# An eight-core, four-layer image kernel: block-by-block opening of layer 2, another order of GpSimd's work in the attention layers, one product for the mixing matrix, and 32 instead of 33 mixing columns in layer 0

## The edit

The first piece of layer 2's group norm holds four images instead of eight, and the stores and the loads of the first blocks follow piece by piece and block by block; the later block loads are split into 32 and 8 rows. In layer 0 GpSimd's b form starts once the modes are ready (`t_ready`), in layer 1 once the group norm is done; its two subtractions for the bf16 parts move into and behind the steps j, ScalarE's spectrum copies move ahead of all three parts in layer 0 and of two in layer 1, and VectorE takes j = 2 and 3 of layer 0 as a whole. The eight products for the mixing matrix become one behind a sum on VectorE. Layer 0 mixes 16 column pairs and leaves out the single 33rd column, whose weights are zero there. In the last round of each attention layer GpSimd's additions of the third round come behind the power of the fourth, ScalarE scales five of the eight images and VectorE three. The diff leaves out declarations of semaphores and lines in which only the running number of the column pairs changes.

```diff
@@ -255,6 +255,7 @@
         CENTRE = even(ZERO + 390)
+        PIECES = ((0, 4), (4, 8), (8, 16), (16, 24), (24, 32))
@@ -389,7 +390,7 @@
             elif k >= 1:
-                dve.wait_ge(S["x_done"], 5 * k)
+                dve.wait_ge(S["x_done"], 3 * k)
@@ -399,13 +400,19 @@
                 link(nc.vector.reciprocal(sb[:, DV:DV + 32], sb[:, RS:RS + 32]), dve, "dve")
-                groups = [[0, NI], [1, 32]]
-                link(nc.vector.tensor_tensor(at(CENTRE, [[32, NI], [1, 32]]), at(BI, [[1, NI], [0, 32]]), at(DV, groups), mult), dve, "dve")
-                link(nc.vector.tensor_tensor(at(CENTRE, [[32, NI], [1, 32]]), at(MN, groups), at(CENTRE, [[32, NI], [1, 32]]), sub), dve, "dve")
-                img, pad, grp = [[128, 8], [4, 32], [1, 4]], [[NP_, 8], [4, 32], [1, 4]], [[0, 8], [1, 32], [0, 4]]
-                for q in range(4):
-                    o, x = XP + HALO + 8 * NP_ * q, XR + 1024 * q
-                    link(nc.vector.tensor_tensor(at(o, pad), at(x, img), at(CENTRE + 256 * q, [[32, 8], [1, 32], [0, 4]]), sub), dve, "dve")
...
+                def centre(n0, n1):
+                    c, groups = [[32, n1 - n0], [1, 32]], [[0, n1 - n0], [1, 32]]
+                    link(nc.vector.tensor_tensor(at(CENTRE + 32 * n0, c), at(BI + n0, [[1, n1 - n0], [0, 32]]), at(DV, groups), mult), dve, "dve")
+                    link(nc.vector.tensor_tensor(at(CENTRE + 32 * n0, c), at(MN, groups), at(CENTRE + 32 * n0, c), sub), dve, "dve")
...
+                for n0, n1 in PIECES:
+                    if n0 < 8:
+                        centre(n0, 4 if n0 == 0 else NI)
+                    m = n1 - n0
+                    o, x = XP + HALO + NP_ * n0, XR + 128 * n0
+                    img, pad, grp = [[128, m], [4, 32], [1, 4]], [[NP_, m], [4, 32], [1, 4]], [[0, m], [1, 32], [0, 4]]
+                    link(nc.vector.tensor_tensor(at(o, pad), at(x, img), at(CENTRE + 32 * n0, [[32, m], [1, 32], [0, 4]]), sub), dve, "dve")
@@ -433,8 +440,9 @@
-        ZOWN = 2
+        ZOWN = (4, 2)
         NKP = 17
+        KP_COUNT, KP_BASE = (NKP - 1, NKP), (0, NKP - 1, 2 * NKP - 1)
@@ -485,15 +493,23 @@
         def _(sp):
-            def load_blocks(u):
...
-                sp.wait_ge(S["xp2_stored"], 48 if u < 2 else 96)
+            def load_blocks(u, b0=0, b1=NB):
...
+                if b0 == 0:
+                    sp.wait_ge(S["xp2_stored"], 16 * (2 + (u + 1 if u < 2 else len(PIECES))))
+                if u == 0:
+                    for block_ in range(b0, b1):
+                        for shift in range(3):
+                            src = bass.AP(tensor=scratch_x2, offset=block_ * RB * (NI * NP_ + 2) + shift, ap=[[NI * NP_ + 2, RX], [1, BLK]])
+                            sp.dma_start(at_part(x_rows, block_ * BLK + RX * shift * x_rows.shape[1], [[1, BLK]], RX), src).then_inc(S[f"first_blocks{block_ // 2}"], 16)
+                    return
...
                 for shift in range(3):
-                    src = bass.AP(tensor=scratch_x2, offset=BLK * u + shift, ap=[[NI * NP_ + 2, RX], [RB * (NI * NP_ + 2), NB], [1, BLK]])
-                    sp.dma_start(at_part(x_rows, (u % 2) * NB * BLK + RX * shift * x_rows.shape[1], [[BLK, NB], [1, BLK]], RX), src).then_inc(S[f"blocks_loaded{u % 2}"], 16)
+                    for row, rows in ((0, 32), (32, 8)):
+                        src = bass.AP(tensor=scratch_x2, offset=BLK * u + shift + row * (NI * NP_ + 2), ap=[[NI * NP_ + 2, rows], [RB * (NI * NP_ + 2), NB], [1, BLK]])
+                        sp.dma_start(at_part(x_rows, (u % 2) * NB * BLK + (RX * shift + row) * x_rows.shape[1], [[BLK, NB], [1, BLK]], rows), src).then_inc(S[f"blocks_loaded{u % 2}"], 16)
@@ -530,16 +546,17 @@
                                      at(PARTS[i], [[NQ // 2, 3], [1, w]], 32 * g, 32 * g + 32)).then_inc(S["parts_moved"], 16)
-                sp.wait_ge(S["xb_ready"], 4 * (L + 1))
-                sp.dma_start(scratch_xb.ap().rearrange("n f y -> f n y"), at(XB, [[KY, NI], [1, KY]], 0, 99)).then_inc(S["xb_stored"], 16)
+                    if i == 0:
+                        sp.wait_ge(S["xb_ready"], 4 * (L + 1))
+                        sp.dma_start(scratch_xb.ap().rearrange("n f y -> f n y"), at(XB, [[KY, NI], [1, KY]], 0, 99)).then_inc(S["xb_stored"], 16)
                 sp.wait_ge(S["xb_stored"], 16 * (L + 1))
-                for kp in range(NKP):
-                    k = L * NKP + kp
+                for kp in range(KP_COUNT[L]):
+                    k = KP_BASE[L] + kp
@@ -562,12 +579,14 @@
                 sp.dma_start(flat, at(ZERO, [[1, n]], 0, rows * pitch // n)).then_inc(S["xp2_stored"], 16)
-            for q in range(4):
-                sp.wait_ge(S["xp2_raw"], q + 1)
-                lo, hi = 8 * NP_ * q + (2 if q else 0), 8 * NP_ * (q + 1) + 2
+            for i, (n0, n1) in enumerate(PIECES):
+                sp.wait_ge(S["xp2_raw"], i + 1)
+                lo, hi = NP_ * n0 + (2 if i else 0), NP_ * n1 + 2
                 sp.dma_start(scratch_x2.ap()[2 * HALO:2 * HALO + H, lo:hi], at(XP + lo, [[1, hi - lo]])).then_inc(S["xp2_stored"], 16)
-                if q == 0:
-                    load_blocks(0)
+                if i == 0:
+                    load_blocks(0, 0, 2)
+                elif i == 1:
+                    load_blocks(0, 2, NB)
                      load_blocks(1)
@@ -674,6 +693,10 @@
                 gp.wait_ge(S["v_terms"], L + 1)
+                if L == 0:
+                    gp.wait_ge(S["t_ready"], 1)
+                else:
+                    gp.wait_ge(S["xn_ready"], 4 * (L + 1))
@@ -688,24 +711,26 @@
                 part = lambda i: sb[:, PARTS[i]:PARTS[i] + 3 * n // 2].bitcast(bf16)
-                gp.wait_ge(S["hi_ready"], L + 1)
-                nc.gpsimd.tensor_tensor(f, f, part(0), sub).then_inc(S["r1_ready"], 1)
-                gp.wait_ge(S["mid_ready"], L + 1)
-                nc.gpsimd.tensor_tensor(f, f, part(1), sub).then_inc(S["r2_ready"], 1)
...
                 gp.wait_ge(S["t_ready"], L + 1)
-                for j in range(ZOWN, KJ):
+                for j in range(ZOWN[L], KJ):
+                    if j == (6, 2)[L]:
+                        gp.wait_ge(S["hi_ready"], L + 1)
+                        nc.gpsimd.tensor_tensor(f, f, part(0), sub).then_inc(S["r1_ready"], 1)
...
-                for kp in range(NKP):
+                gp.wait_ge(S["mid_ready"], L + 1)
+                nc.gpsimd.tensor_tensor(f, f, part(1), sub).then_inc(S["r2_ready"], 1)
...
+                if L == 0:
+                    gp.wait_ge(S["z_used"], KJ)
+                    nc.gpsimd.memset(at(SY + 32, [[66, NI], [33, 2]]), 0.0).then_inc(S["sy_cleared"], 1)
+                for kp in range(KP_COUNT[L]):
...
                     for c in range(8):
-                        k = (L * NKP + kp) * 8 + c
+                        k = (KP_BASE[L] + kp) * 8 + c
@@ -742,14 +767,16 @@
                         q = second_round(i - 1)
-                        for k in (2 * q, 2 * q + 1)[:2 if q < NU // 2 - 1 else 1]:
+                        if q == 2:
+                            continue
+                        for k in (2 * q, 2 * q + 1) if q < 3 else (4, 5):
...
-            gp.wait_ge(S["x_done"], 10)
+            gp.wait_ge(S["x_done"], 6)
@@ -799,30 +826,35 @@
-                act.wait_ge(S["b_form"], L + 1)
+                if L:
+                    act.wait_ge(S["b_form"], L + 1)
...
                 part = lambda i: sb[:, PARTS[i]:PARTS[i] + 3 * NQ // 2].bitcast(bf16)
-                nc.scalar.activation(part(0), f, ACT.Copy).then_inc(S["hi_ready"], 1)
+                if L:
+                    nc.scalar.activation(part(0), f, ACT.Copy).then_inc(S["hi_ready"], 1)
+                for u in range(4):
+                    act.wait_ge(S["xb_psum"], L * 4 + u + 1)
+                    nc.scalar.activation(sb[0:99, XB + 512 * u:XB + 512 * u + 512], bank[2 + u % 2][0:99, :], ACT.Copy).then_inc(S["xb_ready"], 1)
+                if L == 0:
+                    act.wait_ge(S["b_form"], 1)
+                    nc.scalar.activation(part(0), f, ACT.Copy).then_inc(S["hi_ready"], 1)
...
                 nc.scalar.activation(part(2), f, ACT.Copy).then_inc(S["lo_ready"], 1)
-                for u in range(4):
-                    act.wait_ge(S["xb_psum"], L * 4 + u + 1)
-                    nc.scalar.activation(sb[0:99, XB + 512 * u:XB + 512 * u + 512], bank[2 + u % 2][0:99, :], ACT.Copy).then_inc(S["xb_ready"], 1)
@@ -877,9 +909,10 @@
                         act.wait_ge(S["out_factors"], NU // 2 * L + q + 1)
-                        for k in (2 * q, 2 * q + 1):
+                        units = ((2 * q, 4), (2 * q + 1, 4)) if q < NU // 2 - 1 else ((2 * q + 1, 1), (2 * q, 4))
+                        for k, images in units:
                             f = 8 * (q % 2) + 4 * (k % 2)
-                            for n in range(4):
+                            for n in range(images):
@@ -1008,8 +1041,8 @@
                     for f, tf in enumerate((2 * KJ, 3 * KJ, 0)):
```

(52 more changed lines are left out.)

## The computation

```python
x = x + L0(gn(x))        # x: (2, 32, 128, 128)
x = x + L1(gn(x))
x = x + L2(gn(x))
x = x + L3(gn(x))

# L0 and L1, for the 32 images t of a batch and 32 heads h
xn = inorm(xa)
k, q = fno(xn, wK, 64 x 64), fno(xn, wQ, 64 x 64)   # low modes of an FFT times weights, plus a pointwise skip
v = fno(xn, wV, 128 x 128)
p = softmax(q k^T / 64)                             # (h, t, s)
a = inorm(fno(p v, wP, 128 x 128) + xa)             # wP: 32 columns of modes in layer 0, 33 in layer 1
m = fno(gelu(fno(inorm(a), wM0)), wM1)              # each fno with an inorm of its spectral part
out = inorm(m) + a

# L2
y = repeat(x + bias, 2, 2)
y = leaky_relu(conv(y, up_filter), 0.2) * sqrt(2)
out = conv(y, dn_filter)[::2, ::2]
```

## Where the time went without the edit

| What | Value |
|---|---|
| Time, median of 3 runs | 955.52 us (952.43 to 956.8) |
| Profiled execution: its own time / span of its slowest core | 953.74 us / 952.0 us |
| Spans of the eight cores | 939.7 to 952.0 us |
| Busy: TensorE products / VectorE / GpSimd / ScalarE | 757.3 (80%) / 560.0 (59%) / 359.3 (38%) / 257.1 us (27%) |
| Chain that ended last, by engine | TensorE 61%, VectorE 19%, GpSimd 7%, ScalarE 5%, issue 3%, DMA 3% |
| Mixing products on VectorE, L1460 | 272 instructions, 126.5 us |

### Its profile

How to read it: one execution, slowest core, us unless ns; L and a number is a source line. 1 busy time by engine, 2 the same in 40 slices (tenths; PEclk the granted TensorE clock), 3 DMA queues, 4 the chain that set the end, 5 groups by cost and what they waited for, 6 DMA issues and landing times.

```text
span 952.0 us, 20677 instructions; the slowest of 8 cores (939.7 to 952.0 us)
## 1 busy us (share of the span) xinstructions
PE 757.3 (80%) x8412; PEld 543.4 (57%) x8412; DVE 560.0 (59%) x1575; ACT 257.1 (27%) x627; POOL 359.3 (38%) x501
## 2 busy tenths in 40 slices
PE   0676999999985278699999998208999999577896
PEld 0653766698874264376669887203344444357794
DVE  3896589657587687758957669571111211463462
ACT  0321022234655322002223575501211111041110
POOL 6784288626345863438854645510000000100000
PEclk9999799989885587889989996558999999889898
DMA  7653011110000056201100000037379970048501
GB/s 207 158 85 77 3 46 47 47 54 2 2 1 1 22 115 94 60 9 46 49 14 2 2 2 1 0 100 204 97 130 139 156 152 1 1 90 173 107 13 30
DMA packets 84619, 60.46 MB, mean 64 GB/s; under 512 B 49128, under 2 KB 69772, under 8 KB 84396
## 3 DMA queue, kind: packets, MB, share of 16 engines
q1 hardware_dynamic: 84525, 59.14, 29.2%
HBM read 47.30 MB, written 8.86 MB: 59 GB/s over the span
## 4 chain that ended last, share of the span: by engine, by line
PE 61%; DVE 19%; POOL 7%; ACT 5%; issue 3%; DMA 3%; SPq 1%; DVEq 0%; POOLq 0%
PE bank L1202 8%; PE bank L1090 6%; PE bank L1220 5%; PE bank L1057 5%; PE bank L1284 3%; PE bank L1035 3%; PE bank L1159 3%; PE bank L1069 3%; PE bank L1302 3%; DVE columns L1409 2%; PE bank L1207 2%; POOL columns L613 2%; PE bank L1118 2%; DVE low_columns L394 2%; ACT columns L884 2%
## 5 line engine op out<-in xcount | busy, mean ns | idle before, releaser
L711 POOL TENSOR_TENSOR columns<-columns 128x128 f32<-128x128 f32 (+1 forms) x272 | 121.5, 449 | 76.7 <-DVE columns L1460 75.2
L1460 DVE TENSOR_TENSOR columns<-bank,columns 128x384 f32<-128x384 f32 (+1 forms) x272 | 126.5, 536 | 17.7 <-PE bank L1057 17.7
L1671 DVE SCALAR_TENSOR_TENSOR columns<-bank,columns 128x512 f32<-128x512 f32 x40 | 26.1, 688 | 129.1 <-ACT columns L898 129.1
L613 POOL TENSOR_TENSOR columns<-columns 128x132 f32<-128x132 f32 (+4 forms) x70 | 56.4, 805 | 100.3 <-DVE columns L1510 89.7
L1202 PE MATMUL bank<-x_rows,up_mats 120*128 120x512 f32 x160 | 76.1, 619 | 20.2 <-DMA x_rows<-scratch_x 20.2
L768 POOL MEMSET columns<- 128x4160 f32 x1 | 3.6, 3565 | 190.7 <-DVE low_columns L1676 190.7
L338 PE MATMUL bank<-low_columns 128*128 128x8 f32 (+2 forms) x72 | 15.1, 330 | 71.1 <-DVE low_columns L394 58.4
L1057 PE MATMUL bank<-columns,low_columns 96*128 96x384 bf16 (+1 forms) x272 | 64.5, 336 | 6.0 <-DVE columns L1460 2.0
L723 POOL TENSOR_TENSOR low_columns<-low_columns 128x8 f32<-128x8 f32 (+1 forms) x32 | 64.0, 2005 | 9.2 <-DVE low_columns L367 7.3
L1202 PEld LDWEIGHTS bank<-x_rows,up_mats 120*128 120x128 f32 x160 | 29.3, 193 | 61.5 <-issue 61.3
L1090 PE MATMUL bank<-columns 128*32 128x128 f32 (+1 forms) x1632 | 59.6, 281 | 0.4 <-POOL columns L711 0.3
(11 more groups left out here) (212 smaller groups left out, 1517.8 us busy)
## 6 DMA issues: line engine op xcount, KB each, us to landing
x_rows<-scratch_x SPq DMA_DIRECT2D x24, 418.8 KB
columns<-in_w3r SPq DMA_DIRECT2D x14, 520.0 KB, 11.9
columns<-in_w3i SPq DMA_DIRECT2D x14, 520.0 KB, 17.0
columns<-scratch_xb SPq DMA_DIRECT2D x32, 192.0 KB
scratch_xn<-columns SPq DMA_DIRECT2D x8, 512.0 KB, 3.8
columns<-scratch_xn SPq DMA_DIRECT2D x8, 512.0 KB, 11.2
low_columns<-in_x SPq DMA_DIRECT2D x4, 512.0 KB, 7.8
columns<-columns SPq DMA_DIRECT2D x18, 108.0 KB, 2.3
```

The costliest lines, as they stand in the source:

```text
L613: link(nc.gpsimd.tensor_tensor(o, a, b_, op), gp, "pool")
L711: nc.gpsimd.tensor_tensor(form(1), form(0), form(1), add).then_inc(S["comb_ready"], 1)
L1460: v.tensor_tensor(sb[:, o:o + n], bank[(0, 1, 2, 7)[c % 4]][:, 0:n], sb[:, x:x + n], mult).then_inc(S["bx_ready"], 1)
```

## Timing with the edit

| What | Before | After |
|---|---|---|
| Time, median (lowest to highest) | 955.01 us (952.43 to 956.8) | 933.45 us (926.73 to 936.8) |
| Profiled execution: its own time / span of its slowest core | 953.74 / 952.0 us | 935.81 / 934.0 us |
| Spans of the eight cores | 939.7 to 952.0 us | 916.5 to 934.0 us |
| Granted TensorE clock, median of each half of the chip | 0.878 and 0.881 | 0.875 and 0.892 |
| Busy: TensorE products / VectorE / GpSimd / ScalarE | 757.3 / 560.0 / 359.3 / 257.1 us | 754.8 / 563.0 / 345.9 / 254.6 us |

A forecast was written before the change was run, and what follows sets the result against it. The prediction took chains, not TensorE's work, to bound the stages touched; gains at layer 2's opening, the layers' ends, GpSimd's order, the mixing matrix and the 33rd column summed to 26 us: 930 us, range 920 to 941 us.

The forecast's parts named there:

- Layer 2's opening: Before layer 2's first product: a four-image first piece and small loads shorten the 20.24 us wait, 8 us gained.
- The mixing matrix: Both attention layers: its 3.62 us of products become one sum and one product, about 1 us; 4.6 us gained in both.
- The 33rd column: Layer 0's mixing: leaving out this column saves about 2.7 us, estimated from eight products of at most 0.54 us.
- The layers' ends: Each attention layer's end: moving GpSimd's last power ahead of two additions and sharing the last scaling gains 2.9 us, 5.8 together.
- GpSimd's order in layer 1: Separating GpSimd's b form and subtraction from VectorE's passes and a copy: about 9 us gained, 3.5 and 2.9 given back, net 2.6.
- Layer 0: Layer 0's opening: the same balance of GpSimd's order as in layer 1 gives about 2.1 us.
- The slower path: Held-back b form stalls layer 0's score products, delays both exponentials, small loads queue: 962 us; slower by over 0.5%: 0.02.

## Afterwards

### Why the prediction came out as it did

**The outcome.** The prediction was 930 us, 26 us less than before; the time is 933.45 us, 22.3 us less by the ratio of 0.9766. The main cause is not one part but several serial waits that the change shortens independently, each shown in the stretches of the trace: the order of GpSimd's work, above all when it forms the b form, its products for the weights of V and P (about 9.8 us net in both attention layers, of which a higher granted clock made 2.8), layer 2's opening (7.5 us), the mixing matrix (4.7), the 33rd column (3.1) and the layers' ends (1.5 in layer 1, about as much at equal clock in layer 0). These come to 28; a lower granted clock in the stretch behind layer 0's mixing gave about 3 back, which leaves the 25.2 us that the cores' traces show up to layer 3 (median of their differences). Layer 3, which was not changed, took 2.4 us more, and the times show 22.3. With GpSimd's order put back alone the kernel took 7.4 us more, with layer 2's opening 6.2, and with the mixing matrix, the column and the layers' ends together 14.8, lower clocks among it.

**Layer 2's opening, predicted 8 us: held.** The first centred piece is ready 3.2 us earlier, the loads from there to the first product take 5.5 us less, and about 1.2 us is lost again at the sixth block, where TensorE waits for the next loads: 7.5 us. With the old pieces and loads put back the first product waits 19.90 us again, and the kernel took 938.66 us.

**The mixing matrix, predicted 4.6 us for both layers: held.** From the exponential to the first mixed product it is 4.83 us instead of 7.20 in each layer: 4.7 us. The added sum of VectorE takes 0.58 us, the one product 0.64 us in place of 3.62.

**The 33rd column, predicted 2.7 us: held.** Layer 0's mixing lost 3.05 us on the median core; with the column, the eight products and the old layers' ends put back it takes 4.2 us more. Some of either is clock: at a granted clock of 1.00 it takes 73.2 us with the column and 70.9 without, 2.3 us.

**The layers' ends, predicted 2.9 us each: this term was mis-sized, and measured 1.5 in layer 1 and 0.5 to 2.0 at equal clock in layer 0.** GpSimd's last power of the variances no longer waits for two additions, but these now run right behind it, beside VectorE's factors: 1.22 and 1.18 us where the same operations took 0.23 and 0.17 before. From the power to the last scaling it is 2.98 us instead of 0.98, a cost for which the forecast had no term. With the additions held back until the factors are made, they strike VectorE's scaling instead (2.88 us for 1.06), and only half a microsecond per layer is gained.

**GpSimd's order in layer 1, predicted 9 us gross and 2.6 net: the mechanism held, two sizes of what it gives back did not, and they cancel.** The passes beside the b form fell from 2.42 to 1.22 us, which gives 6.55 us; the copy that a subtraction stretched fell from 3.35 to 0.21 us, which gives about 3.4 with the operations around it. The b form in its new place slows the small operations, 1.28 us for 0.16, and that costs 5.6 us where 3.5 were forecast. The exponential was to lose 2.9 us behind GpSimd's second subtraction, the lo part (ScalarE's last bf16 copy of the b form) and ScalarE's table load; it lost some 1.1 to 1.3: with the exponential ahead of the lo part the stretch from the terms fell from 30.17 to 28.87 us, and before the change it took 28.9 to 29.2 us on the cores at a granted clock of 0.89 to 0.94. That comes to about 3.2 us. The measured 6.0 us hold 2.8 more, because all eight cores had 0.98 or 0.99 in this stretch after, and five had 0.84 before: luck, as far as the forecast goes. On core 2 a stretch of 10.2 us at half clock (0.50, 1.2 GHz) lies between the terms and the exponential before (366.9 to 377.1 us) and ahead of the terms after (338.8 to 349.0); why it moved stays open. That the slow passes come from GpSimd's products and not from the stores beside them is shown: with the b form started early again and the stores as they are, the passes take 2.43 us.

**Layer 0, predicted 2.1 us net: measured about 3 to 4.** Up to the first term of the scores 7.1 us are gone, and 3.3 come back up to the exponential, each as the median of the cores' differences; over both at once it is 2.8 us. Of what comes back, 2.7 us are there because ScalarE takes the lo part and then loads the table before the exponential: from the exponential's last input step to its start it took 4.60 us, and 1.93 with the lo part moved behind it. The forecast had only a balance carried over from layer 1 here, without rows of its own, and granted clocks from 0.83 to 1.00 are in the measured figures, so that the number came near is partly luck.

**The sum, predicted 26 us: within its range, but by errors that cancel.** The attention layers gave 4 to 5 us more than forecast, 2.8 of it by the clock, and the layers' ends about 2.8 less. A lower clock, which had no term, took 3 back behind layer 0's mixing, where the same instructions took 122.4 us at a granted clock of 0.82 and 126.6 at 0.79, and five of the eight cores ran at 0.81 or less there, two before the change. Layer 3 took another 2.4 back as the median of the cores' differences, for which no run shows the cause on every core, and 7.8 on the slowest core, where the clock fell (135.5 us at 0.76, 127.7 at 0.89). What decides which core loses the clock, and whether the change makes it likelier, stays open; each count is of one execution.

**The slower path, 962 us.** It asked that the held-back b form stall the score products in layer 0 and delay both exponentials by more than was saved, and that the many small loads queue. The exponential of layer 0 was delayed, by 3.3 us, less than half of the 7.1 saved ahead of it; that of layer 1 by some 1.1 us, of 6.55 saved at the passes; and the loads cost 1.2 us at the sixth block.

### What to carry to other kernels

When a trace shows the same VectorE operation at two durations, look at what GpSimd does at that moment. Before moving GpSimd's work, list what it will then stand beside, and price that from a trace: here a pass of 1.22 us doubled, and small operations on a serial chain suffered most, as one of 0.16 us took 1.28 beside GpSimd operations of 1.41 us. Where an engine's program order puts a copy ahead of the one function that needs a new table, the function pays for the copy and the load; here, with the exponential moved ahead, it came 2.7 us earlier in one layer and 1.3 in the other, and the first mixed product followed it by the same 4.83 us.

### What was not expected of the hardware

A tiny VectorE operation can cost as much as a large one: with 128x8 elements 0.16 us alone and 1.28 us beside GpSimd's products of 1.41 us. Two streams of operations side by side can both slow down, not only one: VectorE's passes with two inputs (128x1024) go from 1.22 to 2.43 us, and the seven products of GpSimd from 10.34 to 16.26 us in all. What spares an operation shows too: VectorE's statistics of 32 images take 6.29 us beside those products and 6.30 where GpSimd rests, and its products with one operand in TensorE's accumulator take 1.21 us each beside GpSimd's operations and without them. The Trainium skill says the same in "SBUF — State Buffer", section "Who interferes with whom": an instruction of VectorE with two inputs in that memory contends with a GpSimd instruction that reads it, while one with at most one such input outside the two-port modes does not. The trace agrees, in the 2.43 us of the passes and the 6.29 us of the statistics.

ScalarE's table load takes 1.28 us in every trace here and stands right ahead of the first operation that needs it; with the exponential moved ahead, it ran at 76.91 us, while ScalarE waited anyway. The Trainium skill gives about 1283 ns for it in "ScalarE: Activation LUTs", section "What ACT_TABLE_LOAD costs"; the 1.28 us agree.

The granted clock differs between cores that do the same work at the same time: with the b form started early, layer 1's terms of the scores took 30.1 us at 0.98 and 35.0 us at 0.85 in one execution, as much as the mixing matrix is worth in both layers.
